# Repeated identity transposes on TensorE in four waits at the ends of a gated cross-attention kernel

**Profile.** One profiled execution on the slowest core, in us unless ns is written; L12 is line 12 of the kernel. 1 busy time (PEld: TensorE's weight loads), 2 busy tenths in 40 slices (PEclk: granted clock), 3 DMA queues, 4 the chain that ended last, 5 costly groups with the idle time before them and its releaser, 6 DMA issues.

```text
span 398.7 us, 7149 instructions; the slowest of 8 cores (396.8 to 398.7 us)
## 1 busy us (share of the span) xinstructions
PE 368.1 (92%) x2011; PEld 318.0 (80%) x2011; DVE 287.4 (72%) x427; ACT 227.6 (57%) x384; POOL 269.3 (68%) x206
## 2 busy tenths in 40 slices
PE   2499899999999999999999999999999999989746
PEld 1498789878998889878998899978998789767533
DVE  1587869974897469973897469973896589899432
ACT  3165449852786339752776349662876458958200
POOL 3405717977399948977499939976599869769610
PEclk9999999999999999999999999999999999999968
DMA  7953120013300060014200061015100020430000
GB/s 185 312 178 107 26 107 29 0 54 118 120 2 1 2 210 28 1 54 145 95 1 2 0 213 26 5 50 199 40 2 1 20 88 1 142 151 3 0 0 26
DMA packets 7718, 27.37 MB, mean 69 GB/s; under 512 B 1152, under 2 KB 3200, under 8 KB 5504
## 3 DMA queue, kind: packets, MB, share of 16 engines
q1 hardware_dynamic: 7680, 26.92, 20.3%
HBM read 26.65 MB, written 0.26 MB: 68 GB/s over the span
## 4 chain that ended last, share of the span: by engine, by line
PE 82%; DVE 6%; issue 4%; ACT 3%; DMA 2%; POOL 1%; SPq 1%; DVEq 0%; ACTq 0%; POOLq 0%
PE psum L1096 26%; PE psum L1097 25%; PE psum L1098 25%; PE psum L1140 4%; DMA x_in<-in_x 2%; DVE running_max L762 1%; PE psum L1416 1%; DVE ctx_lo L722 1%; DVE acc L821 1%; ACT scoresT L477 1%; POOL pT_lo L360 1%; DVE oT_lo L808 1%; ACT pT_hi L508 1%; PE psum L1411 1%; DVE psum L804 1%
## 5 line engine op out<-in xcount | busy, mean ns | idle before, releaser
L360 POOL TENSOR_TENSOR pT_lo<-scoresT,pT_hi 128x512 fp32r<-128x512 f32 (+1 forms) x104 | 132.3, 1299 | 60.2 <-ACT pT_hi L508 59.7
L477 ACT ACTIVATE scoresT<-psum 128x512 f32<-128x512 f32 (+1 forms) x104 | 59.2, 594 | 37.4 <-PE psum L1098 31.3
L762 DVE TENSOR_TENSOR running_max<-psum,running_max 128x512 f32<-128x512 f32 (+1 forms) x88 | 60.5, 688 | 17.6 <-ACT scoresT L477 13.4
L508 ACT ACTIVATE pT_hi<-scoresT 128x512 fp32r<-128x512 f32 (+1 forms) x104 | 62.9, 628 | 17.9 <-PE psum L1098 15.7
L774 DVE TENSOR_TENSOR scoresT<-scoresT,psum 128x1024 f32<-128x1024 f32 (+1 forms) x64 | 63.7, 1012 | 7.2 <-PE psum L1140 7.2
L492 ACT ACTIVATE scoresT<-scoresT 128x1024 f32<-128x1024 f32 (+1 forms) x64 | 57.1, 895 | 16.2 <-DVE scoresT L774 16.0
L790 DVE TENSOR_TENSOR psum<-psum,scoresT 128x512 f32<-128x512 f32 x88 | 61.0, 694 | 3.5
L1096 PE MATMUL psum<-ctx_hi,wk_lo 128*128 128x402 f32 (+1 forms) x128 | 46.6, 364 | 15.3 <-DVE ctx_lo L722 15.3
L1096 PE MATMUL psum<-wv_hi,ctx_lo 128*128 128x256 f32 (+1 forms) x208 | 58.7, 282 | 0.0
L1097 PE MATMUL psum<-wv_lo,ctx_hi 128*128 128x256 f32 (+1 forms) x208 | 58.4, 281 | 0.0
L1098 PE MATMUL psum<-wv_hi,ctx_hi 128*128 128x256 f32 (+1 forms) x208 | 58.4, 281 | 0.0
(11 more groups left out here) (131 smaller groups left out, 689.2 us busy)
## 6 DMA issues: line engine op xcount, KB each, us to landing
wq_raw<-in_Wq SPq DMA_DIRECT2D x8, 1024.0 KB, 5.9
wo_raw<-in_Wo SPq DMA_DIRECT2D x7, 1024.0 KB, 5.0
wk_raw<-in_Wk SPq DMA_DIRECT2D x8, 256.0 KB, 2.6
wv_raw<-in_Wv SPq DMA_DIRECT2D x4, 512.0 KB, 3.6
ctx_raw<-in_ctxT SPq DMA_DIRECT2D x4, 402.0 KB, 10.2
last_wo_raw<-in_Wo SPq DMA_DIRECT2D x1, 1024.0 KB, 7.8
WbT<-in_WbT SPq DMA_DIRECT2D x1, 1024.0 KB, 9.3
ctx_raw<-in_ctxT SPq DMA_DIRECT2D x4, 201.0 KB, 4.9
```

Of the source, the lines that this page charges most:

```text
L360: pool.tensor_tensor(lo[0:n, :], sT[0:n, kt, :], f32(hi[0:n, :]), ALU.subtract)\
L477: act.activation(sT[0:n, kt, :], bank(kt % S_RING)[0:n, :], ACT.Copy).then_inc(s_ev, 1)
L508: act.activation(p_slot(g, kt)[0][0:n, :], sT[0:n, kt, :], ACT.Copy).then_inc(p_hi_s, 1)
L762: dve.tensor_tensor(rmax[0:n, :], bank(kt % S_RING)[0:n, :], so_far, ALU.max).then_inc(mx_s, 1)
```

**Old kernel.**

| what | value |
|---|---|
| time, median of 3 runs | 400.19 us (399.9 to 400.44) |
| the profiled execution | 400.2 us, its slowest core's span 398.7 us |
| spans of the cores | 396.8 to 398.7 us |
| mean granted TensorE clock | 0.986 to 0.990 |
| TensorE matmuls | busy 368.1 us, 92% of the span |
| TensorE's share of the chain that ended last | 82% |
| VectorE / ScalarE / GpSimd busy | 287.4 / 227.6 / 269.3 us |

**Computes.**

```python
def xattn(query, kv, Wq, bq, Wkv, bkv, Wo, bo):      # 32 heads, 8 kv heads, head size 128
    q = (query @ Wq + bq).reshape(B, L, 8, 4, 128)
    k_, v_ = jnp.split(kv @ Wkv + bkv, 2, axis=-1)   # kv: (4, 1601, 512)
    scores = jnp.einsum('blkgd,bmkd->bkglm', q, k) * scale
    o = jnp.einsum('bkglm,bmkd->blkgd', jax.nn.softmax(scores, -1), v)
    return o.reshape(B, L, 4096) @ Wo + bo
x = x + jnp.tanh(g_xattn[0]) * xattn(_layernorm(x), ctx_4096, Wq, bq, Wkv, bkv, Wo, bo)   # x: (4, 256, 512)
# ffn: base layer 512x512 plus 8 rank-16 experts, the top 2 of them by a router
x = x + jnp.tanh(g_ffn[0]) * ffn(_layernorm(x), W_base, b_base, W_router, A_stack, B_stack)
```

**Change tried.** A helper puts `n` transposes of the identity into bank 2 of the accumulator memory, with no wait and no semaphore of their own; nothing reads what they write. It is called 32 times' worth ahead of the first key matmuls, once the identity is there, 44 between the second and the third quarter of the first key chunk, 16 ahead of the last group's projections, and 42 behind them, ahead of the transposes of the second layernorm's result.

```diff
+        def keep_warm(n):
+
+            for _ in range(n):
+                nc.tensor.transpose(bank(2, P), ident[:, :], ident[:, :])
+
...
-        keys(0, 0)
+        pe.wait_ge(id_rdy, 2)
+        keep_warm(32)
+        keys_part(0, 0, 0)
+        keys_part(0, 0, 1)
+        keep_warm(44)
+        keys_part(0, 0, 2)
+        keys_part(0, 0, 3)
         for kt in range(0, 2):
             value_tile(0, kt)
         x_transposes()
...
         project(g, 3)
+        keep_warm(16)
         for h in range(0, 4):
             project(g + 1, h)
 
 
+        keep_warm(42)
         pe.wait_ge(f_xn_s, 1)
         for k in range(DC):
             ins = nc.tensor.transpose(bank(0 if k < 2 else 3)[:, k % 2 * P:(k % 2 + 1) * P],
```

**Outcome.** New time over old: 0.9921, so faster.

The kernel takes 397.76 us (median; 395.68 to 397.95) against 400.44 us before in the same runs: a ratio of 0.9921, interval 0.9896 to 0.9945, so some 3.2 us (2.2 to 4.2) or 0.8% faster. The two medians are 2.7 us apart; the ratio goes by all comparable runs together.

What follows compares the result with a forecast made beforehand. TensorE was taken as the path at both ends, at half speed after waits. Gains of 1.1 + 1.5 + 1.4 = 4.0 us, less a little for remaining clock dips, gave 396.3 us, range 395.1 to 398.3.

Steps and rivals of the forecast that it cites:

- The start: First key chunk: six key matmuls save 0.15 us each, eight value matmuls 0.1 each, 1.7 us, counted as 1.1.
- The last projections: Last group's projections at the end: eight at 0.43 us instead of 0.23, 1.5 us, all on the path.
- the stretch behind the layernorm: After the second layernorm: first two transposes 0.4 us, router product halved 1.0, sum 1.4; base layer hides behind VectorE.
- So none should be late: Once the clock is up: 44 transposes take 4.0 us of 5.5 waited, 16 take 1.4 of 2.1, 42 take 3.8 of 4.8.
- should arrive: The start's 1.1 us reaches the end, as TensorE runs without a gap to 36 us and mostly to the end.
- a little for clock dips that stay: Small unsized deduction from the summed gain of 4.0 us, for remaining clock dips.
- The second fall at the end: Granted clock of 0.50 in 388 to 390 us, some 3 to 4 us after TensorE fell idle for the layernorm.
- about 404.5: Time in us if the clock does not rise on the transposes and nothing is won; slower had chance 0.04.
- its own delays of 2.2 and 2.8 us: Without a clock rise, the 44 end 2.2 us behind the context and the 42 end 2.8 behind the layernorm.
- The forecast's strongest way to a slower time: The clock does not rise on these transposes, the 44 and 42 end late, nothing is won: about 404.5 us.

**Why the prediction was right, and where it missed.**

The forecast was 396.3 us (395.1 to 398.3), 4.0 us faster; measured were 397.76 us, and 3.2 us by the ratio of 0.9921 (2.2 to 4.2). The interval holds the 4.0, so the shortfall of 0.8 us is not clear of noise by time; the falls behind it are read from traces.

The main cause of the gain is the one that was forecast: TensorE no longer enters the matmuls at the two ends at the lower of its two clock levels (1.2 instead of 2.4 GHz). With the start's transposes alone the kernel was 1.3 us faster (ratio 0.9968), with the end's alone 2.0 us (0.9949), and with both 3.2. In the traces of the two slowest cores, before and after, the granted clock from 378 to 380 and from 388 to 390 us went from 0.50 to 1.00.

- **The start was forecast at 1.1 us: right.** Six key and nine value matmuls (the forecast counted eight) ran at full speed, a saving of 1.8 us, and the transposes of the normalised x had to wait 0.50 us, as VectorE was not as much earlier. From the third context part to these transposes the slowest core took 4.67 us instead of 5.81.
- **The last projections were forecast at 1.5 us, the stretch behind the layernorm at 1.4: right.** From the first projection to the layernorm's transposes the slowest core took 7.9 us instead of 9.4, from there to VectorE's output operation 7.64 instead of 8.97. Without the 16 transposes ahead of the projections two of four cores were back at 9.2 and 9.4 us; without the 42 behind them the last stretch took 8.9 to 9.6 us on all six cores that could be read. These are two falls, each held off by its own group.
- **"So none should be late" held on all eight cores for the 16 and the 42, but a transpose was sized too small.** It was taken as 0.09 us; the groups of 16 and 42 took 1.91 and 4.75 us, 0.11 each. The 42 ended 0.27 us before the layernorm's result came. The same group a tenth longer would have been late. What the forecast left out is a group that ends too early: on three traced cores of these experiments the context came 2.0 to 2.2 us after the end of the 44, and the clock fell at the start in spite of them.
- **The step that failed is that the start's gain "should arrive", with only "a little for clock dips that stay".** Near 40 us TensorE waits for the last split of the context, for 1.7 to 2.4 us or not at all, depending on the core, and behind some of these waits the clock fell to 0.50. In the profiles of the two kernels and of the experiments that left this place as it was, it fell behind 7 of 15 waits of 2.22 to 2.44 us, the longest of them not among the seven, and behind none of the shorter ones. A core that falls loses 1.5 us (10.25 us from that wait's end to the next group's query without the fall, 11.74 with it), and with eight cores one is hit in most executions. In three of the five runs of the full change the slowest core had the mean clock of 0.994 that this fall leaves in the traces, in a fourth 0.996, as cores with the fall at the start have (and some cores of the kernel with the end's transposes alone, so its place is open); these four took 397.6 to 398.0 us, the one without took 395.68, below the forecast. The profile of before had such waits (up to 2.29 us) and a clock of 1.00 behind all of them, and the forecast took that one execution for the rule; in 7 of 21 further runs of the kernel before the slowest core carried the mark of a third fall.
- **Our first explanation of the shortfall went too far.** It said that the start's earlier arrival makes this fall and so uses up its own gain. The kernel with the end's transposes alone has the fall as well (a wait of 2.24 us, then 0.50), and the start alone still brings 1.3 us. Whether the start's transposes make it more frequent stays open. The slowest core had its mark in 8 of 12 runs with the start alone and in 7 of 21 of before, but in 3 of 5 with the full change and in 6 of 9 with the end alone; of the 15 waits, six of nine were followed by a fall with the start's transposes and one of six without.
- **Two slips of the forecast do not touch its sum.** The second fall at the end, read as 388 to 390 us and "some 3 to 4 us after TensorE fell idle", had begun near 385 us (a granted clock of 0.69 from 384 to 386); 388 lies 6.5 us behind. And the slower time, "about 404.5", does not follow from its own delays of 2.2 and 2.8 us, which added to 400.2 make 405.2.

What the wait near 40 us is made of is shown. VectorE's gated residual takes 0.75 us alone and 2.9 us while GpSimd splits the second query weight (the three cores of the full change that wait 2.3 to 2.4 us); where it takes 1.54 us, the context split behind it takes 2.91 instead of 0.97 (the two that wait 1.7). Put earlier, the residual took 0.75 on all cores; on four of eight the context split was stretched instead, to 2.95 us, and TensorE waited 1.46. The Trainium skill (GPSIMD Engine Reference, Key points) states that GpSimd shares its SBUF interfaces with VectorE and contends with VectorE's instructions that have two SBUF inputs; both operations have two, and the trace agrees: on the three cores of the full change where both began ahead of GpSimd's long operation, the residual took 0.75 us, the split 1.05 to 1.28, and TensorE did not wait.

The forecast's strongest way to a slower time was that transposes do not raise the clock. The first key matmuls follow 32 transposes and nothing else, and start 0.18 us apart, the full speed, against 0.34 before; so they do raise it. The Trainium skill (TensorE: Matmul & The Clock Gate, Part 4: PE-mode transpose) says that the full clock does not engage for transpose mode, as it does not count as busy in the same way. These float32 transposes of the identity, which the profile lists as matmuls, behave otherwise, and the measurement decides.

**What to carry to other kernels.**

Read TensorE's speed from the distance between matmul starts behind every wait of some 2 us or more, at both ends and in the middle, on all cores; where it is halved, dummy transposes in the wait ahead bring back what the stretch behind them lost, if they end before the data comes and not long before it. The gains of two such places added up here within the intervals, 1.3 and 2.0 us to 3.2. On eight cores a rare event can set the time of most executions: the mark of the fall near 40 us was on 4 of 40 cores in the runs of the full change, and on the slowest core in three of five. One profile without it says little: compare the clock of the slowest core over several runs.

**What the runs showed of the hardware.**

- A fall of the clock behind a wait is not decided by the wait's length alone: ahead of the last projections the same wait of 2.1 us was followed by 0.50 on six cores of the kernel before and by 1.00 on two.
- The granted clock reads 1.00 from 0 to 20 us in the kernel before, while its matmuls start at half speed until 19.6 us; for the slow stretch at the start of that kernel only the distances tell.
- A fall cost about as much in three places: 1.5 us among three-part matmuls at 40 us, 1.5 in the last projections, 1.3 to 1.9 behind the layernorm.
- Where VectorE's context split and GpSimd's split of the query weight met, the order decided. With the residual put earlier, the context split took 0.98 to 1.13 us on the three cores where it began up to 0.46 us ahead of GpSimd's, and 2.95 us on the four where it began 0.28 us behind.
